# Ranks of groups by diagonals, shared products on GpSimd, a second shared gate and up product among the input turns

**Profiler page.** The page is one execution under the profiler, slowest core; times in us unless marked ns, Lnnn a source line. Parts: engine busy times, 40 slices in busy tenths (PEclk is TensorE's granted clock), DMA queues, the critical chain, the costliest instruction groups (busy, mean ns, idle before and its releaser), DMA issues.

```text
span 769.4 us, 13922 instructions
## 1 busy us (share of the span) xinstructions
PE 704.4 (92%) x4837; PEld 630.0 (82%) x4837; DVE 503.0 (65%) x1301; ACT 340.3 (44%) x700; POOL 383.2 (50%) x446
## 2 busy tenths in 40 slices
PE   4899988988999991688999999999999999999997
PEld 2444556878999990587999999999999999999996
DVE  3999997965666664768666575675575674644433
ACT  2463624244666665454354344444434533443321
POOL 5886956257766604554264363363562652332320
PEclk9999998998999995699999999999999999999999
DMA  7665614957996763422021020020020110000000
GB/s 244 209 145 143 141 38 103 203 139 205 260 308 196 167 152 101 144 56 69 1 63 35 2 69 29 1 83 15 16 80 4 32 52 1 1 16 1 1 14 14
DMA packets 44435, 68.34 MB, mean 89 GB/s; under 512 B 7376, under 2 KB 32112, under 8 KB 44368
## 3 DMA queue, kind: packets, MB, share of 16 engines
q0 software_dynamic: 10032, 28.58, 16.7%
q1 hardware_dynamic: 34240, 38.84, 15.7%
q10 hardware_dynamic: 96, 0.04, 0.0%
HBM read 50.63 MB, written 14.70 MB: 85 GB/s over the span
## 4 chain that ended last, share of the span: by engine, by line
PE 52%; DVE 4%; POOL 3%; ACT 2%; issue 1%; DMA 0%; DVEq 0%; POOLq 0%
PE psum L1546 19%; PE psum L1531 9%; PE psum L1578 9%; PE psum L1591 5%; PE psum L1564 3%; PE psum L1619 2%; PE psum L1606 1%; PE psum L1629 1%; POOL rows_back L1831 1%; DVE lora_w_lo L1929 1%; PE psum L1647 1%; PE psum L1637 1%; PE psum L1660 1%; PE psum L1667 1%; DMA rows_back<-slots_scratch,comb_idx 0%
## 5 line engine op out<-in xcount | busy, mean ns | idle before, releaser
L2063 DVE TENSOR_TENSOR hid<-hid,psum 128x256 f32<-128x256 f32 x112 | 46.8, 420 | 142.6 <-ACT hid L1717 142.6
L1546 PE MATMUL psum<-am_hi,lora_w_hi 128*128 128x256 f32 x448 | 126.9, 283 | 1.6 <-DVE hid L2063 1.6
L1851 POOL TENSOR_TENSOR hid<-hid,ratio_sb 128x256 f32<-128x256 f32 x55 | 41.1, 747 | 172.5 <-DVE hid L2063 172.1
L1546 PE MATMUL psum<-am_hi,lora_w_lo 128*128 128x256 f32 x448 | 127.0, 283 | 0.0
L1546 PE MATMUL psum<-am_lo,lora_w_hi 128*128 128x256 f32 x448 | 126.8, 283 | 0.0
L1717 ACT ACTIVATE hid<-psum 128x256 f32<-128x256 f32 x112 | 42.8, 383 | 174.1 <-PE psum L1546 174.0
L1082 POOL DMA_INDIRECT rows_in<-y_scratch,slot_token x79 | 77.4, 980 | 38.2 <-issue 29.1
L1546 PEld LDWEIGHTS psum<-am_hi,lora_w_hi 128*128 128x128 f32 x448 | 85.8, 191 | 1.8 <-POOL am_lo L1862 1.8
L1546 PEld LDWEIGHTS psum<-am_hi,lora_w_lo 128*128 128x128 f32 x448 | 85.7, 191 | 0.0
L1546 PEld LDWEIGHTS psum<-am_lo,lora_w_hi 128*128 128x128 f32 x448 | 85.7, 191 | 0.0
L1831 POOL DMA_INDIRECT rows_back<-slots_scratch,comb_idx x64 | 64.1, 1002 | 38.1 <-POOLq L720 21.8
(11 more groups left out here) (267 smaller groups left out, 2035.5 us busy)
## 6 DMA issues: line engine op xcount, KB each, us to landing
slots_scratch<-y_out SPq DMA_DIRECT2D x39, 256.0 KB, 4.1
stage<-in_moe_weights SPq DMA_DIRECT2D x18, 384.0 KB, 3.7
moe_w_lo<-in_moe_weights POOLq DMA_DIRECT2D x18, 384.0 KB, 6.9
lora_stage_early<-in_lora_weights SPq DMA_DIRECT2D x9, 384.0 KB, 4.0
x_sb<-in_x SPq DMA_DIRECT2D x4, 512.0 KB, 6.1
ctx_t<-in_ctx_t SPq DMA_DIRECT2D x4, 512.0 KB, 7.4
y_scratch<-y SPq DMA_DIRECT2D x8, 256.0 KB, 2.2
x_sb<-shared_out POOLq DMA_DIRECT2D x4, 512.0 KB, 5.3
```

Source lines behind the costliest of these rows:

```text
L1546: last = nc.tensor.matmul(x_banks[F % 2][:, w * GT:(w + 1) * GT], wp, ap, start=False, stop=(half == 1 and k == 2), skip_group_check=True)
L2063: nc.vector.tensor_tensor(f[:, F % 2, k, :], f[:, F % 2, k, :], x_banks[F % 2][:, GT:2 * GT], ALU.mult)\
```

**Starting point.**

| what | value |
|---|---|
| time, median of 3 runs | 773.23 us (771.11 to 774.23) |
| the profiled execution's own time | 771.2 us |
| its span | 769.4 us |
| TensorE busy over the span | 704.4 us, 92% |
| VectorE, ScalarE, GpSimd busy | 503.0, 340.3, 383.2 us |
| 120 to 130 us: TensorE, VectorE busy; granted clock | 8.06, 6.12 us of 10; 0.75 |
| 130 to 140 us: the same | 9.76, 9.42 us; 0.91 |
| 140 to 150 us | 10.00, 9.38 us; 1.00 |
| 150 to 160 us | 10.00, 9.33 us; 1.00 |
| 160 to 170 us | 7.03, 6.50 us; 0.96 |
| 170 to 180 us | 9.46, 4.60 us; 0.69 |
| VectorE, picking of the two groups | 129.72 to 131.50 and 132.10 to 133.89 us |
| VectorE, masks of the groups on the choice | two times 0.63 us |
| ScalarE, silu of step 0 | 128.31 to 128.91 us |

**Computes.**

```python
def _route(hidden, gate_weight, bias):
    scores = jax.nn.sigmoid(hidden @ gate_weight.T)
    scores_for_choice = scores + bias[None, :]
    grp = scores_for_choice.reshape(T, N_GROUP, epg)             # 4 groups of 4
    group_scores = jax.lax.top_k(grp, 2)[0].sum(-1)
    group_idx = jax.lax.top_k(group_scores, TOPK_GROUP)[1]       # 2 groups stay
    ...
    masked = jnp.where(score_mask, scores_for_choice, -jnp.inf)
    topk_idx = jax.lax.top_k(masked, TOP_K)[1]                   # 4 experts
    topk_weight = jnp.take_along_axis(scores, topk_idx, axis=1)
...
topk_weight = topk_weight / (topk_weight.sum(-1, keepdims=True) + 1e-20) * ROUTED_SCALE
...
act = jax.nn.silu(g) * u
routed = jnp.einsum('ntf,nhf,tn->th', act, down_w, weight_matrix)
out = routed + _swiglu(hidden, sh_gate_w, sh_up_w, sh_down_w)    # the shared expert
```

**Patch.** The second gate and up product moves into the first phase, among the input turns. The groups are ranked by pairwise comparisons of shifted slices, in place of two rounds of picking the first maximum; the masks become one tensor_scalar and one scalar_tensor_tensor. The products of steps 1 to 5 move from VectorE to GpSimd; ScalarE copies their up halves from PSUM to SBUF for it, and the loads of the later low weights are issued between them. GpSimd also takes the two products of the expert weights. The ranks and the slot table take other places in TensorE's order, the token numbers in ScalarE's, and the residual additions in GpSimd's.

```diff
-SHARED_EARLY = 1
+SHARED_EARLY = 2
+POOL_PRODUCTS = range(1, 6)
+LOWS_BEHIND = {1: (8, 9), 2: (10, 11, 12), 3: (13, 14, 15), 4: (16, 17)}
...
-RANK_STEP = 2
+RANK_STEP, TABLE_STEP = 1, 4
...
-            shared_products(nc, banks, w_hi, w_lo, x_hi, x_lo, 0, (0,))
+            shared_products(nc, banks, w_hi, w_lo, x_hi, x_lo, 0, (0, 1)).then_inc(shared_done, 1)
             turn_rows(FIRST_HALF)
-            shared_products(nc, banks, w_hi, w_lo, x_hi, x_lo, 0, (1,)).then_inc(shared_done, 1)
+            pe.wait_ge(lo_split, 16 * (LOWS_EARLY - 1))
             for e in range(FIRST_HALF + 1, PAIRS_T):
+                if e < PAIRS_T - 2:
+                    pe.wait_ge(x_added, PAIRS_T - 1)
+                    shared_products(nc, banks, w_hi, w_lo, x_hi, x_lo, 1, (0,))
+                if e == PAIRS_T - 1:
+                    pe.wait_ge(x_added, PAIRS_T)
+                    shared_products(nc, banks, w_hi, w_lo, x_hi, x_lo, 1, (1,)).then_inc(shared_done, 1)
                 turn_rows(e)
                 logits(e - 1)
...
-def pick_first_max(dve_step, nc, values, shape, order, scratch):
-
-
-    top, hit, top_hit = scratch
-    top_wide, top_hit_wide = top.unsqueeze(2).broadcast_to(shape), top_hit.unsqueeze(2).broadcast_to(shape)
-    dve_step(nc.vector.reduce_max(top, values, axis=AX.X))
-    dve_step(nc.vector.tensor_tensor(hit, values, top_wide, ALU.is_equal))
-    dve_step(nc.vector.tensor_tensor(hit, hit, order, ALU.mult))
-    dve_step(nc.vector.reduce_max(top_hit, hit, axis=AX.X))
-    dve_step(nc.vector.tensor_tensor(hit, hit, top_hit_wide, ALU.is_equal))
-    dve_step(nc.vector.scalar_tensor_tensor(values, hit, -BIG, values, ALU.mult, ALU.add))
-    return hit
...
+    shared_up = ctx_ring[:, 0:2, :]
...
             for m in range(SHARED_STEPS):
+                if m + LAG < SHARED_STEPS:
+                    shared_gate_up(m + LAG)
                 if m == RANK_STEP:
                     slot_ranks()
-                if m + LAG < SHARED_STEPS - 1:
-                    shared_gate_up(m + LAG)
-                if m + LAG == SHARED_STEPS - 1:
-                    slot_table(0)
-                    slot_table(1)
+                if m == TABLE_STEP:
+                    for block in range(HOT_BLOCKS):
+                        slot_table(block)
                 shared_down(m)
-                if m + LAG == SHARED_STEPS - 1:
-                    slot_table(2)
-                    slot_table(3)
-                    shared_gate_up(m + LAG)
...
             def silu_of(m):
                 if m >= SHARED_EARLY:
                     act_eng.wait_ge(gu_done, m + 1 - SHARED_EARLY)
-                nc.scalar.activation(silu[:, m % 2, :], gate_banks[m % 2][:, :], ACT.Silu).then_inc(silu_done, 1)
+                if m - 2 in POOL_PRODUCTS:
+
+                    act_eng.wait_ge(prod_done, m - 1)
+                if m not in POOL_PRODUCTS:
+                    nc.scalar.activation(silu[:, m % 2, :], gate_banks[m % 2][:, :], ACT.Silu).then_inc(silu_done, 1)
+                    return
+                nc.scalar.activation(silu[:, m % 2, :], gate_banks[m % 2][:, :], ACT.Silu)
+                nc.scalar.copy(shared_up[:, m % 2, :], up_banks[m % 2][:, :]).then_inc(silu_done, 1)
...
-                if m == SHARED_STEPS - 3:
+                if m == TABLE_STEP:
                     act_eng.wait_ge(order_done, 4)
                     token_numbers(0)
                 if m == SHARED_STEPS - 2:
-                    token_numbers(1)
-                    token_numbers(2)
                     shared_rows(m // 2 - 1)
                 if m + 1 < SHARED_STEPS:
                     silu_of(m + 1)
+                if m == TABLE_STEP:
+                    token_numbers(1)
+                    token_numbers(2)
...
-            for k in range(LOWS_EARLY, FBLOCKS):
+            def weights_low(k):
                 nc.gpsimd.dma_start(w_lo[:, W_ORDER[k], :], a["moe_weights"][W_ORDER[k]], accum_op=ALU.add)\
                   .then_inc(later_lows, 16)
-            for g in range(TOKEN_GROUPS - 2):
-                add_rows(g)
+
+            def picked_scores():
+                pool.wait_ge(picked_ready, 1)
+                nc.gpsimd.tensor_tensor(weights[:, :, :], scores[:, :, :], picked[:, :, :], ALU.mult).then_inc(order_done, 1)
+
+            def expert_weights():
+                pool.wait_ge(picked_ready, 2)
+                nc.gpsimd.tensor_tensor(weights[:, :, :], weights[:, :, :],
+                                        w_sum[:, :].unsqueeze(2).broadcast_to([P, T, E]), ALU.mult).then_inc(weights_ready, 1)
+
+            def shared_product(m):
+                pool.wait_ge(silu_done, m + 1)
+                pool.wait_ge(prod_done, m)
+                if m >= 2:
+
+                    pool.wait_ge(down_done, m - 1)
+                nc.gpsimd.tensor_tensor(act[:, m % 2, :], silu[:, m % 2, :], shared_up[:, m % 2, :],
+                                        ALU.mult).then_inc(prod_done, 1)
+
+            for m in POOL_PRODUCTS:
+                shared_product(m)
+                for k in LOWS_BEHIND.get(m, ()):
+                    weights_low(k)
+                if m == POOL_PRODUCTS[1]:
+                    picked_scores()
+                    expert_weights()
+                if m == POOL_PRODUCTS[2]:
+                    add_rows(0)
             pool.wait_ge(table_ready, 1)
             pool.wait_ge(weights_stored, 16)
             for i in range(USED_TILES):
-                if i in (4, 8):
-                    add_rows(TOKEN_GROUPS - 2 + i // 8)
+                if i in (2, 4, 8):
+                    add_rows((2, 4, 8).index(i) + 1)
...
+                shared_product(0)
...
-            def pick_group(n):
-                hit = pick_first_max(dve_step, nc, g_score[:, :, :], wide_g,
-                                     order[:, :].unsqueeze(1).broadcast_to(wide_g),
-                                     (top[:, :], g_hit[:, :, :], top_hit[:, :]))
-                if n == 0:
-                    dve_step(nc.vector.tensor_copy(g_mask[:, :, :], hit))
-                else:
-                    dve_step(nc.vector.tensor_tensor(g_mask[:, :, :], g_mask[:, :, :], hit, ALU.add))
+            def rank_groups():
+
+                for d in range(1, G):
+                    ahead, behind = g_score[:, :, 0:G - d], g_score[:, :, d:G]
+                    reach = (G + 1) * (G - d - 1) + 1
+                    nc.vector.tensor_tensor(rest[:, :, G * d:G * d + reach:G + 1], ahead, behind, ALU.is_ge)
+                    last = nc.vector.tensor_tensor(rest[:, :, d:d + reach:G + 1], behind, ahead, ALU.is_gt)
+                dve_step(last)
+                dve_step(nc.vector.reduce_sum(g_rank[:, :, :], rest[:, :, 0:G * G].rearrange("p t (g h) -> p t g h", h=G),
+                                              axis=AX.X))
 
             def drop_groups():
 
-                dve_step(nc.vector.tensor_scalar(g_pen[:, :, :], g_mask[:, :, :], BIG, -BIG, ALU.mult, ALU.add))
-                for per_group, op in ((g_mask, ALU.mult), (g_pen, ALU.add)):
-                    for g in range(G):
-                        of_group = choice[:, :, g * PER:(g + 1) * PER]
-                        last = nc.vector.tensor_tensor(
-                            of_group, of_group, per_group[:, :, g:g + 1].broadcast_to([P, T, PER]), op)
-                    dve_step(last)
+                by_group = choice[:, :, 0:E].rearrange("p t (g q) -> p t g q", q=PER)
+                dve_step(nc.vector.tensor_scalar(g_pen[:, :, :], g_rank[:, :, :], TOP_GROUPS - 0.5, 2 * BIG,
+                                                 ALU.is_lt, ALU.mult))
+                dve_step(nc.vector.scalar_tensor_tensor(by_group, g_pen[:, :, :].unsqueeze(3).broadcast_to([P, T, G, PER]),
+                                                        -BIG, by_group, ALU.add, ALU.min))
...
-            def expert_weights():
-
-                dve_step(nc.vector.scalar_tensor_tensor(weights[:, :, :], rest[:, :, 0:E], -2 * BIG, scores[:, :, :],
-                                                        ALU.is_lt, ALU.mult))
+            def weight_sums():
+
+                dve.wait_ge(order_done, 5)
                 dve_step(nc.vector.reduce_sum(w_sum[:, :], weights[:, :, :], axis=AX.X))
-                dve_step(nc.vector.tensor_scalar_add(w_sum[:, :], w_sum[:, :], 1e-20))
-                dve_step(nc.vector.reciprocal(w_sum[:, :], w_sum[:, :]))
-                dve_step(nc.vector.tensor_scalar_mul(w_sum[:, :], w_sum[:, :], ROUTED_SCALE))
-                nc.vector.tensor_tensor(weights[:, :, :], weights[:, :, :],
-                                        w_sum[:, :].unsqueeze(2).broadcast_to(wide_e), ALU.mult)\
-                  .then_inc(weights_ready, 1)
+                dve_step(nc.vector.tensor_scalar(w_sum[:, :], w_sum[:, :], 1e-20, 1.0 / ROUTED_SCALE, ALU.add, ALU.mult))
+                nc.vector.reciprocal(w_sum[:, :], w_sum[:, :]).then_inc(picked_ready, 1)
 
             def shared_product(m):
```

(26 more changed lines are left out.)

**Effect.** Run time went up by 0.6%.

| | kernel before | changed kernel |
|---|---|---|
| median of 12 runs each | 771.95 us | 777.53 us |
| ratio, 95% interval | 1 | 1.006 (1.0044 to 1.0077) |
| the profiled execution's own time, and span | 771.2, 769.4 us | 775.97, 774.2 us |
| VectorE, GpSimd busy | 503.0, 383.2 us | 502.5, 391.3 us |
| first routed gate and up matmul | 171.30 us | 176.07 us |

One of the twelve runs of the changed kernel took 1790.83 us: it is in the median (777.32 us without it) and not in the ratio, which is that of the fast runs alone.

What follows compares the result with a forecast made beforehand. TensorE and VectorE were taken as both almost full before the routed experts, the second pair of gathered rows ending the stage. Routed work about 2 us sooner gave 773.2 - 2 = 771.2 us, range 767.5 to 776.0 us.

Steps and rivals of the forecast that it cites:

- I expect the slot table about 2.5 us sooner.: Before the routed experts: some 8 us leave VectorE, little reaches the end, so the slot table comes about 2.5 us sooner.
- the addition between the gathers: On GpSimd, one residual addition moves between the gathers, which start 2.5 us sooner, and costs about 1 us.
- The sum: On VectorE, shorter group picking and masks, five products and part of the weights leave: about 8 us.
- wait for GpSimd's product of picked scores: VectorE now waits for this product, queued on GpSimd behind a shared product and three loads; no size given.
- TensorE's gain of 0.3 to 2.6 us from the early gate and up product: Second gate and up product moves into input-turn gaps; the third waits for product 0, perhaps at low clock: 0.3 to 2.6 us.
- The strongest way to the other side: One-hot stage: GpSimd's fourth and fifth products held about 3 us each by VectorE; routed start slips some 4 us, 777 us.

**Why the prediction was wrong.**

The forecast was 771.2 us, 767.5 to 776.0 us; the kernel took 777.53 us, ratio 1.006 to the kernel before (771.95 us beside it). Times "into the phase" count from the sigmoid of the scores, which opens the phase of the experts. One-hots are VectorE's tables of lanes and tiles, which TensorE multiplies into the slot table; product m is the one of silu and up half in step m.

**The main cause is the place of the slot table in TensorE's order.** The change puts all four blocks of the table behind the gate and up product of step 6 and ahead of the down products of steps 4 and 5. TensorE gets there 27.6 us after the phase's start, as early as before, but the last one-hots are done only 33.5 us after it. The table takes 6.4 us, against the 2.3 us that its four blocks took before, and everything behind it on TensorE slips: its last two down products start 42.5 us into the phase in place of 36.2 us. Of these 6.3 us some 4.1 are the table, 0.8 the next down product, which ran at a granted clock of 0.69, and 1.25 a wait for ScalarE's copy of shared rows ahead of the last two. With the table (and ScalarE's token numbers) at its old place, and all else as changed, the kernel took 772.25 us, ratio 0.999 to the kernel before. The new place alone, put into the kernel before (with the token numbers and VectorE's product 6 where that order puts them), took 775.35 us, ratio 1.0029. So it costs half of the loss by itself, and all of it leaves with it. What does the harm is that TensorE gets to the table before the one-hots are there: with the table at its new place and the one-hots 4 us sooner the loss is gone too (below).

**The step that failed: "I expect the slot table about 2.5 us sooner."** VectorE's copy of it came 3.9 us later into the phase (37.5 against 33.6 us). Together with 2.5 us for the addition between the gathers (below) this is as much as the 6.4 us by which the first routed matmul came later into the phase. Two things were wrong in the step.

- *VectorE's saving did not come.* The sum said that some 8 us of work leave VectorE, and let only the wait for GpSimd's product of picked scores stand against it. That wait was there, 3.17 us. Beside it, each of GpSimd's five products held up one VectorE operation: scores, picks, thresholds, tile numbers and a one-hot took 1.34, 1.26, 1.47, 1.64 and 2.29 us, and with GpSimd's products cut to 16 columns 0.28, 0.29, 0.43, 0.23 and 1.24 us, 5.5 us less. 3.2 and 5.5 us use up the 8 us. (The parts that the sum named measure 7.4 us: 2.4 us of picking, 0.9 us of masks, 3.0 us of products, 1.1 us of weights. Product 6 and a wait of 0.5 us at it, which also left the way to the one-hots, bring it to some 8.4 us. The last one-hot work started 32.6 us into the phase, against 32.2 us.) The prediction saw this contention, but only with GpSimd as the one that waits, for its fourth and fifth product; it priced neither the first three nor VectorE's side. With the products cut short the kernel took 772.37 us, ratio 0.9988: one-hots 4 us sooner also end TensorE's wait.
- *The order of the table's copy.* The prediction noted that TensorE has to reach the table, and not that the copy stands behind product 6 on VectorE. Product 6 waits for the down product of step 4, and that one now stands behind the table. The copy was held for 3.3 us after the table was done. Put ahead of product 6 it gave back some 0.3% (ratio 1.0032).

**The products on GpSimd are not the cause by themselves.** With them back on VectorE, and the rest as changed, the kernel took 779.06 us, ratio 1.0071. VectorE then waited 2.95, 1.64 and 1.39 us at its products for TensorE and ScalarE, and the one-hots were as late. Whichever of the two engines has the products, the one-hots are too late for this place of the table.

**TensorE's gain of 0.3 to 2.6 us from the early gate and up product was nothing.** The third gate and up product ended 8.47 us into the phase in both kernels. It waited for product 0 as forecast, began 2.2 us sooner, and ran at the lower clock, 5.07 us against 2.85 us. The low end of the forecast gain had the right mechanism and was still too high. No kernel was run with this move alone.

**The addition between the gathers was priced at 1 us, and measured 2.5 us.** From the first gather to the turn of the fourth tile's rows the changed kernel took 12.3 us (163.01 to 175.31 us), the kernel before 9.8 us. The fourth gather was issued no later after the first (6.05 against 6.23 us), but its rows landed later, and ScalarE's copy of the last shared rows waited 5.53 us for the addition. Moved ahead of the gathers it gave back some 0.2% (ratio 1.0038). Together with the copy's move it gave no more (ratio 1.0031), and with the table at its old place nothing that can be measured (1.001 against 0.999). In the changed kernel these costs lie beside TensorE's delay: with both moves its last down products still start 42.7 us into the phase.

**The strongest way to the other side** (GpSimd's fourth and fifth product held by about 3 us each, 777 us) had the right time by luck. The pair of engines was right, but these products took 2.11 and 1.82 us, less than 1 us above the 1.27 us of the first. And it lacked the order of the table, without which the loss does not come about: with the table at its old place four VectorE operations are stretched all the same, the one-hots are as late, and the kernel is as fast as before.

What stays open is how far the ratios add up: 0.29% for the place alone and 0.7% for undoing it in the changed kernel are from two surroundings, and the intervals are some 0.15% to either side. Nor is it shown where a gain of the change went: the ranks and masks alone brought the kernel before to a ratio of 0.9972, and with the table at its old place the changed kernel, which has them too, stands at 0.999.

**What to carry to other kernels.**

Before a group of matmuls that waits for another engine is moved up in TensorE's order, compare the time at which TensorE will reach it with the time at which its last operand will be there. Work that was behind the wait and needs nothing of it (here two down products) belongs in front. When operations move from VectorE to GpSimd, price both engines' operations on SBUF beside them, from the first to the last. And look at each in-order queue for an operation, ready early, that now stands behind one that waits (here the table's copy behind a product).

**What the runs showed of the hardware.**

- *GpSimd and VectorE exclude each other for a whole operation.* A VectorE sum of 64 columns took 1.34 us beside a GpSimd product that began 0.01 us earlier and took 1.27 us; without the long product it took 0.28 us. Held were tensor_tensor operations with both inputs in SBUF and tensor_scalar operations; a tensor_reduce beside a GpSimd product kept its 0.42 us. It works both ways: a GpSimd product of 16 columns that began 0.02 us behind a VectorE one-hot of 1.23 us took 1.28 us, and one with nothing beside it 0.21 us. The one that begins first goes on undisturbed: in the kernel with the table at its old place the picks began 0.02 us ahead of a GpSimd product and kept their 0.29 us, and the product took 1.41 us. The Trainium skill, "SBUF — State Buffer", section "Who interferes with whom", says that VectorE and GpSimd share a pair of SBUF ports, which whichever issues first holds for its whole instruction, for VectorE operations with two SBUF inputs (against a GpSimd operation that reads SBUF) or in a mode with two ports, and never for tensor_reduce on this chip. By that rule the five durations are what one expects, and the traces agree. The short product beside the one-hot:

```profile
146.08 1.23 DVE L1230 TENSOR_TENSOR lane_hot<-lanes,lane_of 128x2048 f16<-128x2048 f16 x1
146.10 1.28 POOL L1084 TENSOR_TENSOR moe_act<-moe_silu,ctx_ring 128x16 f32<-128x16 f32 x1 [0.51 <-PE psum L833]
```

- *An idle time of 3.77 us was followed by the lower clock, one of 2.60 us was not.* The gate and up product behind the longer one began with a matmul of 0.79 us, and each next one started 0.43 us on, until 133.25 us (granted clock 0.53 over the product); behind the shorter one, in the kernel before with the table's place changed, the first took 0.50 us and the product was done after 2.86 us (granted clock 1.00). Idle time just ahead is not all that counts: in the kernel before a gate and up product ran at a granted clock of 0.54 after an idle time of only 0.33 us, behind small matmuls of the router.
- *The kernel's first phase varies by some 3 us between executions.* In three kernels with the same first phase the phase of the experts began at 123.57, 123.96 and 126.62 us, so that single spans could not be compared, and times from the start of the phase could.
